# Attention in a fused two-layer block: the factor on the softmax sums moves into the halves of the transposed weights, and the router's logits are read for fifteen tiles at once

## The chip, the cores and the metric

The kernel runs on one core of one Trainium2 chip. The metric is device time in microseconds (us) of one execution; the median over several executions is given, and one further execution is profiled. TensorE (PE in the profile) multiplies matrices and writes into eight PSUM banks of 512 words of 4 bytes per partition; VectorE (DVE), ScalarE (ACT) and GpSimd (POOL) do the elementwise work; SyncE (SP) issues transfers.

## The reference, cut to what matters

Two layers over 2 x 1024 tokens of 256 numbers. Each layer adds a mixing term and then a mixture of eight experts with the best two of them per token. Only the first mixing term and the router behind it are touched here:

```python
q = rmsnorm(einsum('bqd,dhe->bqhe', layernorm(x), Wq), scale_q)   # 16 heads of 64
k = rmsnorm(einsum('bkd,dhe->bkhe', ctx, Wk), scale_k)            # 77 context rows
v = einsum('bkd,dhe->bkhe', ctx, Wv)
attn = softmax(einsum('bqhe,bkhe->bhqk', q / 8, k), axis=-1)
x = x + einsum('bqhe,hed->bqd', einsum('bhqk,bkhe->bqhe', attn, v), Wo) + bo
...
logits = layernorm(x).reshape(T, D) @ router_w                    # 8 experts
probs = softmax(logits); top_p, top_e = top_k(probs, 2)
```

## The kernel before, in words

The 2048 tokens are 16 tiles of 128 (`NT = 16`). Each engine has a program of its own, and semaphores order them. The attention is a software pipeline over steps `s` (0 to 24): in one step each engine serves several tiles at different stages, in an order that is written out by hand in the loops `for s in range(NT + 9)` (for GpSimd L636, ScalarE L834, VectorE L1133, TensorE L1626). Products are made in two halves of 16 bits: a value is stored as a high half and a low half (`_hi`, `_lo`), and the helper `three` (line 1472 is the matmul in `mm`) adds three products.

The path of a tile `i` through the attention:

- TensorE projects the queries (`q_proj`), ScalarE copies the high half and squares (L816, L819), VectorE makes the low half (`q_lo`, L1114).
- TensorE makes the scores of 16 heads x 77 context rows = 1232 columns and the sums of squares (`scores`). VectorE reads the sums of squares (`q_ms`, L1077) and subtracts from each head's scores their maximum (`shift`, L1084 to L1094).
- GpSimd raises the mean squares to the power of -1/2 (`q_rms`, L621) and multiplies the scores by the result (`scale_scores`, L628). ScalarE takes the exponential (`exp`, L824).
- VectorE sums the exponentials of each head (`sums`, L1101), takes the reciprocal (L1103) and multiplies it by `PS` = 1024 (L1104). GpSimd multiplies the exponentials by that (`norm_weights`, L633). One further column (`NS`) of the buffers `pb` holds the constant `PS`; it carries the bias `bo`.
- TensorE transposes the weights in three groups of 4, 4 and 2 blocks of 128 columns (`weights_t`, L1595); ScalarE copies each group into its high half (`pt_hi`, L831), VectorE subtracts for the low half (`pt_lo`, L1109); TensorE multiplies by the projected values (`attn`), and VectorE adds the result to the residual (`add_attn`, L1119) and takes its statistics (L996 to L1000).
- GpSimd makes the reciprocal deviation (`rstd`, L607 and L608), ScalarE the normed row (L754, L766), VectorE its low half (`norm_lo`, L987), a transfer or TensorE turns it, and TensorE makes the router's logits, 8 columns (`logits`). VectorE reads them into `lg` (L1126).

`LOG` is one place of eight columns in bank 5, so TensorE may write the next tile's logits only when VectorE has read the last ones (semaphore `logits_read`). Bank 5 also holds the last heads' scores and the sums of squares. `q_ms` therefore waits for the logits of tile `i - 6`, and `logits` on TensorE waits for `scores_shifted`.

Beside this, each step from 6 on splits one chunk of expert weights: ScalarE the high half (L734, for every second chunk L737 too), and for every second chunk GpSimd the low half (`split_lo`, L599), for the others VectorE (L1068). From step 17 on, no new tiles enter and the pipeline drains; then `route(0)` sorts the tokens by expert (L1208 on).

Of the kernel before, what the change touches and what calls it, by code (L numbers as in the profile page):

```python
# [7 lines left out]
ALU = mybir.AluOpType  # L8
ACT = mybir.ActivationFunctionType
AX = mybir.AxisListType  # L10

P = 128
# [51 lines left out]
def build(nc, x, ctx_t, wq, wk, wv, scale_q, scale_k, wo, bo, rw0, w_in0, b_in0, w_out0, b_out0,  # L64
          cw1_t, cw2_t, cb, rw1_t, rb1, w1_t, b1, w2_t, b2, out):
    T, D = x.shape
    DC = D // P
    NT = T // P
# [7 lines left out]
    NS = NH * L  # L76
    KC = math.ceil(NS / P)
    E = rw0.shape[1]
# [5 lines left out]
    WS = 64.0  # L84
    PS = 1024.0
# [8 lines left out]
    with ExitStack() as ctx:  # L94
# [5 lines left out]
        def sem(name):  # L100
            if name not in sems:
                sems[name] = ctx.enter_context(nc.semaphore(name))
            return sems[name]
# [15 lines left out]
        bank = [PSUM[:, i, :] for i in range(8)]  # L119
# [7 lines left out]
        pb2, at = carve(W1R, at, [KC * P], F32)  # L127
# [21 lines left out]
        pb01, at = carve(W2R, at, [2, KC * P], F32)  # L149
# [3 lines left out]
        rs, at = carve(W2R, at, [2, NH], F32)  # L153
        pt, _ = carve(SLR, 0, [2, 2, KC, P], F16)
# [26 lines left out]
        rws = sb("rws", [P, 2, 2, DC, E], F16)  # L181
# [11 lines left out]
        lg = sb("lg", [P, NT, E], F32)  # L193
# [22 lines left out]
        for store, src in ((wb_in, w_in0), (wb_out, w_out0)):  # L216
            v = store.rearrange("p (e s n) -> p e s n", s=2, n=per)
            g = CH // per
# [100 lines left out]
        NG = len(groups)  # L319
        score_banks = PSUM[:, 3:6, 0:6 * L].rearrange("p b (h k) -> p b h k", k=L)  # L320
        SSQ = bank[5][:, 320:320 + NH]
        LOG = [bank[5][:, 400:400 + E]] * 2
        LOG1 = [bank[4][:, 400:400 + E], bank[5][:, 400:400 + E]]
        q_ps = PSUM[:, 1:3, :].rearrange("p b (j t) -> p (b j) t", t=P)
        o_ps = bank[0][:, 0:D]
# [209 lines left out]
        def _(pool):  # L535
# [37 lines left out]
            link(g.memset(mv[:, 0, :, :], 1.0))  # L573
            link(g.memset(pb01[:, :, NS:KC * P], 0.0))
            link(g.memset(pb2[:, NS:KC * P], 0.0))
            g.memset(pb2[:, NS:NS + 1], PS)
            g.memset(pb01[:, :, NS:NS + 1], PS)
            link(g.memset(ones[:, :], 1.0))
            g.memset(ones8[:, :], 1.0)
            link(g.memset(rounding[:, :, :], 0.0))  # L580
# [145 lines left out]
        def _(act):  # L726
# [99 lines left out]
            def pt_hi(i, n):  # L826
                a, b = groups[n]
                act.wait_ge(sem("weights_tr"), NG * i + n + 1)
                if i >= 2:
                    act.wait_ge(sem("attn_done"), i - 1)  # L830
                s_.activation(pt[:, i % 2, 0, a:b, :], bank[6 + (NG * i + n) % 2][:, 0:(b - a) * P].rearrange(  # L831
                    "p (c t) -> p c t", t=P), ACT.Copy).then_inc(sem("pt_hi"), 1)

            for s in range(NT + 9):  # L834
                if 0 <= s - 2 < NT:
# [113 lines left out]
        def _(dve):  # L949
# [3 lines left out]
            def link(ins):  # L953

                chain[0] += 1
                ins.then_inc(sem("dve_chain"), 1)
                dve.wait_ge(sem("dve_chain"), chain[0])
# [139 lines left out]
            def sums(i):  # L1097
                dve.wait_ge(sem("exp_done"), i + 1)
                if i >= 2:
                    dve.wait_ge(sem("weights_ready"), i - 1)  # L1100
                link(v.tensor_reduce(rs[:, i % 2, :], pb[i % 3][:, 0:NS].rearrange("p (h k) -> p h k", k=L), axis=AX.X,  # L1101
                                     op=ALU.add))
                link(v.reciprocal(rs[:, i % 2, :], rs[:, i % 2, :]))  # L1103
                v.tensor_scalar(rs[:, i % 2, :], rs[:, i % 2, :], PS, None, ALU.mult).then_inc(sem("row_sums"), 1)  # L1104

            def pt_lo(i, n):
                a, b = groups[n]
                dve.wait_ge(sem("pt_hi"), NG * i + n + 1)
                v.tensor_tensor(pt[:, i % 2, 1, a:b, :], bank[6 + (NG * i + n) % 2][:, 0:(b - a) * P].rearrange(  # L1109
                    "p (c t) -> p c t", t=P), pt[:, i % 2, 0, a:b, :], ALU.subtract).then_inc(sem("pt_lo"), 1)  # L1110

            def q_lo(i):
                dve.wait_ge(sem("q_sq"), i + 1)
# [9 lines left out]
            def logits(layer, i):  # L1123
                dve.wait_ge(sem("logits_done"), NT * layer + i + 1)
                if layer == 0:
                    v.tensor_scalar(lg[:, i, :], LOG[i % 2], 1.0 / WS, None, ALU.mult).then_inc(sem("logits_read"), 1)  # L1126
                else:
                    if i == 0:
                        dve.wait_ge(sem("rb_loaded"), 16)
                    v.scalar_tensor_tensor(out=lg[:, i, :], in0=LOG1[i % 2], scalar=1.0 / WS, in1=rbb[:, :],  # L1130
                                           op0=ALU.mult, op1=ALU.add).then_inc(sem("logits_read"), 1)

            for s in range(NT + 9):  # L1133
                if 0 <= s - 2 < NT:
                    q_lo(s - 2)
                for n in vw_at(s - 1)[::2]:
                    vw_lo(n)
                if s == VW_STEPS:
                    mean_bias()
                if 0 <= s - 6 < NT:  # L1140
                    add_attn(s - 6)
                if 2 <= s < 6:
                    x_stats(range(3 * s - 2, 3 * s + 1))
                if 0 <= s - 6 < NT:
                    stats(ln1, s - 6)
                if 0 <= s - 5 < LEAD:
                    pt_lo(s - 5, 0)
                    pt_lo(s - 5, 1)
                if 0 <= s - 4 < LEAD + 1:
                    sums(s - 4)  # L1150
                if 0 <= s - 5 < NT:
                    pt_lo(s - 5, 2)
                if 0 <= s - 2 < NT:
                    q_ms(s - 2)
                if 0 <= s - 8 < NT:
                    logits(0, s - 8)
                if 0 <= s - 2 < NT:
                    shift(s - 2)
                if s == 0:
                    split_lo(0)  # L1160
                    split_lo(1)
                if 2 <= s < NT:
                    norm_lo(ln0, s)
                if s == 0:
                    norm_lo(ln0, 1)
                if LEAD < s - 3 < NT:
                    sums(s - 3)
                if 0 <= s - 6 < NT:
                    norm_lo(ln1, s - 6)
                if LEAD <= s - 4 < NT:  # L1170
                    pt_lo(s - 4, 0)
                    pt_lo(s - 4, 1)
                if s == 0:
                    k_norm()
                    k_lo()
                if s == 2:
                    mean()
                if s == 3:
                    split_lo(3)
                if 0 <= s - 6 < NT and (PRE + s - 6) % 2:  # L1180
                    split_lo(PRE + s - 6)

            def route(layer):
# [12 lines left out]
                cand, masked = cut(3), cut(4)  # L1196
                hot = hot_of(layer)
                counts = r[:, 1216:1216 + 64]
                dve.wait_ge(sem("logits_read"), NT * (layer + 1))
                if layer == 0:  # L1200
                    dve.wait_ge(sem("consts_ready"), 1)
                cur = lg[:, :, :]
# [265 lines left out]
        def _(pe):  # L1468
# [5 lines left out]
            def three(o, ah, al, bh, bl, first, last):  # L1474

                mm(o, ah, bh, first, False)
                mm(o, ah, bl, False, False)
                return mm(o, al, bh, False, last)
# [86 lines left out]
            def scores(i):  # L1565
                pe.wait_ge(sem("q_lo"), i + 1)
                if i == 0:
                    pe.wait_ge(sem("kb_ready"), 2)
                if i >= 1:
                    pe.wait_ge(sem("scores_shifted"), i)  # L1570
                if i >= 7:
                    pe.wait_ge(sem("logits_read"), i - 6)
                b = i // (NT // NB)
                for j in range(NP):
                    kh = kbh[:, j, b].rearrange("p a k -> p (a k)")
                    kl = kbl[:, j, b].rearrange("p a k -> p (a k)")
                    last = three(bank[3 + j // 3][:, PW * (j % 3):PW * (j % 3 + 1)], qh[:, j, :], ql[:, j, :], kh, kl,
                                 True, True)
                    if j == NP - 1:
                        last.then_inc(sem("scores_done"), 1)  # L1580

                    last = mm(SSQ[:, 2 * j:2 * j + 2], qsq[:, j, :], head_sum[:, 0, 0:2], True, True)
                last.then_inc(sem("ssq_done"), 1)
# [25 lines left out]
            def logits(layer, o, i):  # L1609
                if o.n == 1 and i < BY_PE:  # L1610
                    pe.wait_ge(*norm_turned(o, i))
                else:
                    pe.wait_ge(o.cols, i + 1 - (BY_PE if o.n == 1 else 0))
                if i == 0:
                    pe.wait_ge(sem("chunk_lo0"), PRE // 2)
                    pe.wait_ge(sem("chunk_lo1"), PRE // 2)
                if i >= 1 + layer:
                    pe.wait_ge(sem("logits_read"), NT * layer + i - layer)
                if layer == 0:
                    pe.wait_ge(sem("scores_shifted"), min(NT, i + 6))  # L1620
                for dc in range(DC):
                    last = three((LOG1 if layer else LOG)[i % 2], o.xT[:, i % 2, dc, :], o.xT[:, i % 2, DC + dc, :], rws[:, 0, layer, dc, :],
                                 rws[:, 1, layer, dc, :], dc == 0, dc == DC - 1)
                last.then_inc(sem("logits_done"), 1)

# [226 lines left out]
```

## Time and profile before

| | |
|---|---|
| median of 3 runs | 656.78 us (653.52 to 656.86) |
| the profiled execution, its own time | 655.47 us |
| its span, first to last instruction | 653.7 us |
| PE busy | 535.4 us (82%) |
| DVE busy | 523.3 us (80%) |
| POOL busy | 378.4 us (58%) |
| ACT busy | 363.3 us (56%) |
| granted TensorE clock, mean | 0.929 of full |

The shares are means over stages with different limits. The attention pipeline that the change touches takes the time from 22 to 239 us; from 96 to 206 us it repeats itself in pairs of steps of some 22.05 us. "L12" is line 12 of the kernel; an idle time is put down to the instruction that ended last before the wait was over.

### The profile page before, as it was taken

How to read it: one execution, taken by the hardware profiler on the slowest of the kernel's cores; microseconds unless marked ns; L12 is line 12 of the kernel's file. 1: busy time of each engine (PE TensorE's matmuls, PEld its weight loads, DVE VectorE, ACT ScalarE, POOL GpSimd, SP SyncE). 2: the span in 40 equal slices, each digit the busy share in tenths (PEclk: the TensorE clock that was granted, in tenths of full speed). 3: DMA queues.
4: the chain of work that ended last, by engine and by line, in shares of the span. 5: the costliest groups of instructions: out<-in, count | busy, mean ns of one | idle time of the engine just before them, and what ended most of it. 6: DMA issues, size and time to landing. Idle time of an engine off the chain costs nothing.

```text
span 653.7 us, 17775 instructions
## 1 busy us (share of the span) xinstructions
PE 535.4 (82%) x6478; PEld 480.1 (73%) x6478; DVE 523.3 (80%) x1068; ACT 363.3 (56%) x576; POOL 378.4 (58%) x302
## 2 busy tenths in 40 slices
PE   5899999999997734999951655299999999999991
PEld 5898898889897532877731444179999999999991
DVE  4877899999999867799976898767788777887761
ACT  3735486766674643799853687335444444444431
POOL 8157598898889424766217884054555465554332
PEclk9989999999998877899985799589999999999997
DMA  8700213232221353898653542545444544454422
GB/s 298 165 11 17 75 58 86 86 87 86 82 90 49 114 182 133 244 292 269 207 163 111 170 113 65 154 91 59 75 74 79 79 75 78 78 81 75 62 26 25
DMA packets 74229, 71.30 MB, mean 109 GB/s; under 512 B 44257, under 2 KB 64482, under 8 KB 73890
## 3 DMA queue, kind: packets, MB, share of 16 engines
q1 hardware_dynamic: 63250, 50.59, 27.3%
q0 software_dynamic: 10896, 19.58, 16.2%
q8 instruction: 56, 0.92, 0.6%
q14 instruction: 27, 0.22, 0.1%
HBM read 44.83 MB, written 16.53 MB: 94 GB/s over the span
## 4 chain that ended last, share of the span: by engine, by line
PE 41%; DVE 24%; POOL 12%; issue 9%; ACT 6%; DMA 5%; DVEq 1%; POOLq 0%; SPq 0%; ACTq 0%
PE banks L1472 40%; POOL heads L621 3%; POOL rv L614 2%; POOL w_region L628 2%; POOL w_region L633 2%; DVE w_region L1114 2%; DVE slot_region L1109 2%; DMA out<-slot_region,lg 2%; DVE w_region L1101 2%; DMA wb_region<-sorted_y,slots 2%; ACT slot_region L880 1%; PE banks L1691 1%; DVE heads L1084 1%; DVE w_region L1091 1%; ACT w_region L886 1%
## 5 line engine op out<-in xcount | busy, mean ns | idle before, releaser
L1472 PE MATMUL banks<-w_region,wb_region 128*128 (+1 forms) x1000 | 119.3, 277 | 10.1 <-DMA wb_region<-wk 7.2
L710 POOL DMA_INDIRECT out<-slot_region,lg x39 | 66.4, 1703 | 97.8 <-ACT slot_region L932 57.5
L1472 PE MATMUL banks<-w_region 128*128 128x128 f16 (+5 forms) x1484 | 108.5, 230 | 13.4 <-DVE w_region L1114 8.0
L1472 PEld LDWEIGHTS banks<-w_region 128*128 128x128 f16 (+3 forms) x1484 | 103.4, 124 | 18.6 <-DVE w_region L1114 11.6
L1472 PEld LDWEIGHTS banks<-w_region,wb_region 128*128 128x128 f16 (+1 forms) x1000 | 100.2, 106 | 20.6 <-issue 10.7
L1472 PE MATMUL banks<-slot_region,staging 128*128 128x128 f16 x1872 | 110.9, 220 | 0.9 <-ACT slot_region L880 0.7
L1472 PEld LDWEIGHTS banks<-slot_region,staging 128*128 128x128 f16 x1872 | 107.5, 98 | 2.2 <-ACT slot_region L880 0.9
L886 ACT ACTIVATE wb_region<-wb_region 128x1024 f32<-128x1024 f32 x39 | 41.3, 1058 | 90.5 <-DVE wb_region L1315 90.5
L1306 DVE COPY staging<-w_region 128x2048 f16 x78 | 57.3, 737 | 40.8 <-PE banks L1472 40.0
L666 POOL DMA_INDIRECT slot_region<-normed_rows,index x39 | 46.3, 1187 | 36.2 <-DVE index L1280 16.7
L666 POOL DMA_INDIRECT slot_region<-gated_rows,index x39 | 43.3, 1110 | 28.1 <-DVE index L1280 16.5
L1472 PE MATMUL banks<-w_region,slot_region 128*128 128x256 f16 x480 | 56.6, 277 | 1.9 <-DVE slot_region L1109 1.9
L1472 PEld LDWEIGHTS banks<-w_region,slot_region 128*128 128x128 f16 x480 | 47.2, 100 | 8.0 <-DVE slot_region L1109 2.0
L1472 PE MATMUL banks<-wb_region,w_region 128*128 (+1 forms) x302 | 49.3, 302 | 1.3 <-DVE w_region L1053 0.8
L697 POOL DMA_INDIRECT wb_region<-sorted_y,slots x32 | 32.1, 1004 | 30.0 <-DMA sorted_y<-slot_region 22.0
L621 POOL TENSOR_TENSOR heads<-heads,neghalf 128x16 f32<-128x16 f32 x16 | 47.7, 2980 | 2.0 <-DVE heads L1077 2.0
L1315 DVE SCALAR_TENSOR_TENSOR wb_region<-banks,b_s 128x1024 f32<-128x1024 f32 x39 | 47.2, 1210 | 1.5 <-PE banks L1472 1.5
L1322 DVE TENSOR_TENSOR wb_region<-wb_region 128x1024 f16<-128x1024 f32 x39 | 47.2, 1211 | 0.9 <-ACT wb_region L895 0.9
L633 POOL TENSOR_TENSOR w_region<-w_region 128x1232 f32<-128x1232 f32 x16 | 36.1, 2259 | 14.2 <-DVE w_region L1104 13.6
L831 ACT ACTIVATE slot_region<-banks 128x512 f16<-128x512 f32 (+1 forms) x48 | 23.5, 521 | 31.7 <-PE banks L1595 31.7
L895 ACT ACTIVATE wb_region<-wb_region 128x1024 f16<-128x1024 f32 x39 | 40.6, 1042 | 0.1
L628 POOL TENSOR_TENSOR w_region<-w_region,heads 128x1232 f32<-128x1232 f32 x16 | 38.5, 2405 | 1.3
(230 smaller groups left out, 1037.8 us busy)
## 6 DMA issues: line engine op xcount, KB each, us to landing
staging<-w_t SPq DMA_DIRECT2D x24, 512.0 KB, 4.5
sorted_y<-slot_region SPq DMA_DIRECT2D x39, 128.0 KB, 4.4
w_region<-w_t SPq DMA_DIRECT2D x8, 512.0 KB
x_res<-x SPq DMA_DIRECT2D x4, 512.0 KB, 8.3
staging<-w_in SPq DMA_DIRECT2D x4, 512.0 KB, 4.0
normed_rows<-w_region SPq DMA_DIRECT2D x16, 128.0 KB, 1.9
staging<-w_out SPq DMA_DIRECT2D x4, 512.0 KB, 3.8
gated_rows<-wb_region SPq DMA_DIRECT2D x16, 128.0 KB, 2.5
```

The costliest lines, as they stand in the source:

```text
L621: link(g.tensor_tensor(v, v, neghalf[:, 0:1].to_broadcast([P, NH]), ALU.pow))
L628: g.tensor_tensor(p_rows(i), p_rows(i), rq[:, i % 2, :, None].to_broadcast([P, NH, L]), ALU.mult).then_inc(sem("scores_scaled"), 1)
L633: g.tensor_tensor(p_rows(i), p_rows(i), rs[:, i % 2, :, None].to_broadcast([P, NH, L]), ALU.mult).then_inc(sem("weights_ready"), 1)
L666: g.indirect_dma_start(out=m.rows[:, j % m.RING, a, :].bitcast((F16, U32)[layer]), out_offset=None, in_=rows_dram[layer], in_offset=bass.I ...
L697: g.indirect_dma_start(out=ring[:, i % n, c, :], out_offset=None, in_=y_dram, in_offset=bass.IndirectOffsetOnAxis(ap=slots[:, i, c:c + 1], ...
L710: g.indirect_dma_start(out=out, out_offset=bass.IndirectOffsetOnAxis(ap=back[:, j:j + 1], axis=0), in_=m.y[:, j % m.YB, 0, :], in_offset=N ...
L886: s_.activation(v, v, ACT.Gelu_apprx_tanh).then_inc(sem("gelu"), 1)
L895: s_.activation(m.hh[:, j % 2], v, ACT.Copy).then_inc(sem("h_hi"), 1)
L1306: v.tensor_copy(w_slot[:, :, half], src[:, :, half]).then_inc(sem("slot_weights"), 1)
L1315: v.scalar_tensor_tensor(out=m.g[:, j % 2], in0=hidden(m, j), scalar=1.0 / WS, in1=bias[:, :, None].to_broadcast([P, m.HC, m.SW]), op0=ALU ...
L1322: v.tensor_tensor(m.hl[:, j % 2], m.g[:, j % 2], m.hh[:, j % 2], ALU.subtract).then_inc(sem("h_lo"), 1)
L1472: return t.matmul(o, a, b, start=start, stop=stop)
```

## The change

The factor `PS` leaves the row sums and the constant column, and both halves of the transposed weights take it in: the copy of the high half gets a scale, and the subtraction of the low half becomes one instruction with a multiplication in front. The logits of each tile of the first layer get their own eight columns of bank 5 (384 to 511); VectorE reads tiles 0 to 14 in one instruction and tile 15 in another. TensorE's waits for `logits_read` go with it, but for one ahead of tile 15, and the counts that `route` waits for are changed. The second layer's logits are handled as before.

```diff
-        LOG = [bank[5][:, 400:400 + E]] * 2
+        LOG = [bank[5][:, 384 + E * i:384 + E * (i + 1)] for i in range(NT)]
...
-            g.memset(pb2[:, NS:NS + 1], PS)
-            g.memset(pb01[:, :, NS:NS + 1], PS)
+            g.memset(pb2[:, NS:NS + 1], 1.0)
+            g.memset(pb01[:, :, NS:NS + 1], 1.0)
...
                 s_.activation(pt[:, i % 2, 0, a:b, :], bank[6 + (NG * i + n) % 2][:, 0:(b - a) * P].rearrange(
-                    "p (c t) -> p c t", t=P), ACT.Copy).then_inc(sem("pt_hi"), 1)
+                    "p (c t) -> p c t", t=P), ACT.Copy, scale=PS).then_inc(sem("pt_hi"), 1)
...
-                link(v.reciprocal(rs[:, i % 2, :], rs[:, i % 2, :]))
-                v.tensor_scalar(rs[:, i % 2, :], rs[:, i % 2, :], PS, None, ALU.mult).then_inc(sem("row_sums"), 1)
+                v.reciprocal(rs[:, i % 2, :], rs[:, i % 2, :]).then_inc(sem("row_sums"), 1)
...
-                v.tensor_tensor(pt[:, i % 2, 1, a:b, :], bank[6 + (NG * i + n) % 2][:, 0:(b - a) * P].rearrange(
-                    "p (c t) -> p c t", t=P), pt[:, i % 2, 0, a:b, :], ALU.subtract).then_inc(sem("pt_lo"), 1)
+                v.scalar_tensor_tensor(out=pt[:, i % 2, 1, a:b, :], in0=bank[6 + (NG * i + n) % 2][
+                    :, 0:(b - a) * P].rearrange("p (c t) -> p c t", t=P), scalar=PS, in1=pt[:, i % 2, 0, a:b, :],
+                    op0=ALU.mult, op1=ALU.subtract).then_inc(sem("pt_lo"), 1)
...
                 if layer == 0:
-                    v.tensor_scalar(lg[:, i, :], LOG[i % 2], 1.0 / WS, None, ALU.mult).then_inc(sem("logits_read"), 1)
+                    n = slice(0, NT - 1) if i == NT - 2 else slice(i, NT)
+                    v.tensor_scalar(lg[:, n, :], bank[5][:, 384:384 + NT * E].rearrange(
+                        "p (t e) -> p t e", e=E)[:, n, :], 1.0 / WS, None, ALU.mult).then_inc(sem("logits_read"), 1)
...
-                if 0 <= s - 8 < NT:
+                if NT - 2 <= s - 8 < NT:
                     logits(0, s - 8)
...
-                dve.wait_ge(sem("logits_read"), NT * (layer + 1))
+                dve.wait_ge(sem("logits_read"), 2 + NT * layer)
...
-                if i >= 7:
-                    pe.wait_ge(sem("logits_read"), i - 6)
...
-                if i >= 1 + layer:
-                    pe.wait_ge(sem("logits_read"), NT * layer + i - layer)
+                if layer == 1 and i >= 2:
+                    pe.wait_ge(sem("logits_read"), 2 + i - 1)
+                if layer == 0 and i == NT - 1:
+                    pe.wait_ge(sem("logits_read"), 1)
```

## Rows read from the trace of the kernel before

**Rows 1.** Windows: length; busy (count) of PE, PEld, DVE, ACT, POOL; PEclk, DMA share, GB/s.
```profile
96.00:206.00 110.00, 101.92 (x1295) 96.25 (x1292) 103.38 (x194) 74.36 (x113) 95.62 (x56) 1.00 0.30 84
206.00:239.00 33.00, 22.61 (x195) 18.82 (x195) 24.73 (x49) 16.94 (x28) 17.44 (x15) 0.86 0.32 96
```

**Rows 2.** Chain that ended last: start us, us, what (one pair and neighbours).
```profile
83.16 2.25 POOL w_region L633
...
139.01 0.07 DVE lg L1126
...
148.74 0.26 DVE w_region L1103
...
149.02 0.19 DVE w_region L1104
...
149.28 2.25 POOL w_region L633
...
159.03 0.02 ACT w_region L824
...
193.41 2.25 POOL w_region L633
```

**Rows 3.** Timeline of DVE, same pair: start us, us, instruction, idle before it.
```profile
142.62 1.22 DVE L1068 SCALAR_TENSOR_TENSOR wb_region<-staging,wb_region 128x1024 f16<-128x1024 f32 x1
...
159.69 0.21 DVE L1104 TENSOR_SCALAR w_region<-w_region 128x16 f32<-128x16 f32 x1
160.57 0.43 DVE L1109 TENSOR_TENSOR slot_region<-banks,slot_region 128x256 f16<-128x256 f32 x1 [0.66 <-ACT slot_region L831]
```

**Rows 4.** Timeline of POOL, same pair.
```profile
137.93 2.25 POOL L633 TENSOR_TENSOR w_region<-w_region 128x1232 f32<-128x1232 f32 x1
...
143.11 2.83 POOL L628 TENSOR_TENSOR w_region<-w_region,heads 128x1232 f32<-128x1232 f32 x1
...
159.61 0.26 POOL L608 TENSOR_SCALAR rv<-mv,rv 128x1 f32<-128x1 f32 x1
159.99 2.24 POOL L633 TENSOR_TENSOR w_region<-w_region 128x1232 f32<-128x1232 f32 x1
```

**Rows 5.** Groups by form, DVE and ACT: busy, mean ns of one.
```profile
L1109 DVE TENSOR_TENSOR slot_region<-banks,slot_region 128x512 f16<-128x512 f32 x32 | 20.5, 680 | 0.1
L1053 DVE SCALAR_TENSOR_TENSOR w_region<-banks,w_region 128x512 f16<-128x512 f32 x10 | 6.5, 685 | 3.1 <-ACT w_region L795 3.1
...
L831 ACT ACTIVATE slot_region<-banks 128x512 f16<-128x512 f32 x32 | 17.4, 593 | 15.0 <-PE banks L1595 15.0
L795 ACT ACTIVATE w_region<-banks 128x512 f16<-128x512 f32 x4 | 2.4, 599 | 4.0 <-PE banks L1472 4.0
```

**Rows 6.** Timelines of DVE and PE at the first tiles.
```profile
73.84 0.17 DVE L1104 TENSOR_SCALAR w_region<-w_region 128x16 f32<-128x16 f32 x1
...
78.76 0.41 DVE L1119 SCALAR_TENSOR_TENSOR x_res<-banks,x_res 128x256 f32<-128x256 f32 x1
...
75.17 3.44 PE L1472 MATMUL banks<-w_region,slot_region 128*128 128x256 f16 x30
```

**Rows 7.** Timelines of DVE and POOL while the pipeline drains.
```profile
209.88 1.54 DVE L1104 TENSOR_SCALAR w_region<-w_region 128x16 f32<-128x16 f32 x1
211.33 0.41 DVE L987 TENSOR_TENSOR w_region<-w_region 128x256 f16<-128x256 f32 x1
...
231.49 1.26 DVE L987 TENSOR_TENSOR w_region<-w_region 128x256 f16<-128x256 f32 x1 [1.71 <-ACT w_region L766]
...
238.16 0.16 DVE L1126 TENSOR_SCALAR lg<-banks 128x8 f32<-128x8 f32 x1
...
239.04 0.29 DVE L1208 TENSOR_REDUCE w_region<-lg 128x16 f32<-128x128 f32 x1
...
209.13 2.25 POOL L628 TENSOR_TENSOR w_region<-w_region,heads 128x1232 f32<-128x1232 f32 x1
...
230.33 2.13 POOL L599 TENSOR_TENSOR w_region<-staging,w_region 128x1024 f16<-128x1024 f32 x1
```

More of the change, by code:

```diff
@@ L1621, in logits @@
                 for dc in range(DC):
-                    last = three((LOG1 if layer else LOG)[i % 2], o.xT[:, i % 2, dc, :], o.xT[:, i % 2, DC + dc, :], rws[:, 0, layer, dc, :],
+                    last = three(LOG1[i % 2] if layer else LOG[i], o.xT[:, i % 2, dc, :], o.xT[:, i % 2, DC + dc, :], rws[:, 0, layer, dc, :],
                                  rws[:, 1, layer, dc, :], dc == 0, dc == DC - 1)
```

## The prediction, made before the changed kernel was run

> **What bounds the kernel now.** I read the windows first, to see which engine is full in the stretch that the change touches. In the steady part of the attention, 96 to 206 us, VectorE is busy for 103.4 of 110 us, TensorE for 101.9 and GpSimd for 95.6 [rows 1]. No engine is quite full, so what sets the pace is a loop through several of them, and the chain of waits has to name it. It shows the same pair of steps again and again: six handovers to GpSimd's L633 from 83.16 to 193.41, so five turns of 22.05 us [rows 2]. One turn is: VectorE finishes the row sums; GpSimd starts `norm_weights` (L633) 0.07 us later and works almost without a gap (a weight chunk, the power, `scale_scores`) until ScalarE can start the exponential at 159.03, 9.75 us after its own start; ScalarE takes the exponential and then, queued behind it, `pt_hi` of the last group; VectorE, idle for 0.66 us, takes `pt_lo` (160.57) and works through 10.7 us of its own list to the row sums of the next tile but one [rows 2, 3]. The reader should see that of two steps only one handover of row sums is on this path. The other (L1104 at 159.69) releases GpSimd at 159.99, just as L608 has ended there anyway (159.87), and VectorE then idles [rows 3, 4].
>
> **The change, part by part.**
>
> *The multiplication by PS behind the reciprocal (16 times).* On the chain the reciprocal ends at 149.00 and the multiplication at 149.21, and GpSimd follows 0.07 later [rows 2]. With the increment on the reciprocal, GpSimd starts 0.21 us earlier. VectorE itself is free 0.28 us earlier (148.74 to 149.02), but after this handover it has slack: 0.66 us ahead of the next `pt_lo` [rows 3]. Six handovers of this kind are on the chain: 6 x 0.21 = 1.26 us. Ahead of them one more lies on VectorE's own path, at 73.84; of its 0.28 us only about 0.1 can be used, since `add_attn` at 78.76 would then wait for the attention product, whose matmuls start at 75.17 and take 3.44, to 78.61 [rows 6]. I take 0.1 (between 0 and 0.28).
>
> *The reads of the logits (14 of 16 go).* Each costs VectorE 0.07 us on the chain [rows 2], since the next instruction overlaps its latency. The chain passes one in each pair from 117 us on: four by the last handover, 4 x 0.07 = 0.28 us. A fifth, at 205, is worth nothing: behind it VectorE meets GpSimd's L628, which ends at 211.38 by GpSimd's own queue [rows 7]. VectorE does not become free of TensorE's logits: `q_ms` stands in front of the removed read and keeps its wait for `logits_done`. TensorE's two removed waits are worth nothing either. In VectorE's order the read of a tile came before the `shift` that `scores` and `logits` go on waiting for, so they never ended last.
>
> *The two halves.* No row has `pt_lo` in its new form, but the same operation with the same operands exists: from a bank and a 16-bit tile, 128x512, 685 ns against 680 for the subtraction [rows 5]. For the copy with a factor there is 599 against 593 ns [rows 5]. One turn of the loop holds two wide and one narrow `pt_lo` and one `pt_hi`: about 0.016 us, in six turns 0.1 us lost. The bounds are 0 and, if the small differences were twice as large, 0.2. The constant in column `NS` costs nothing: two memsets with another value.
>
> *The drain, 206 to 239 us.* L1104 takes 1.54 us at 209.88, because GpSimd's L628 (209.13 to 211.38) is running; L987 behind it starts at 211.33 [rows 7]. One might book 1.4 us of gain here. I book 0: L987 itself stretches from 0.41 to 1.26 us at 231.49, under GpSimd's L599 (230.33 to 232.46) [rows 7], so it will inherit the wait and end at 211.7 as now, and GpSimd could not start L633 before 211.38 in any case. The Trainium skill says this too (SBUF — State Buffer, "Who interferes with whom"): a VectorE instruction in a two-port mode, or with two SBUF inputs against a GpSimd instruction that reads SBUF, blocks completely behind it. By that rule the wait passes from one to the other; were only the tensor_scalar subject to it, the sum would be 1.4 us better. The trace agrees with the rule, by the 1.26 us.
>
> *The read of fifteen tiles.* 120 columns cost about what L1208 does with 128, 0.29 us, against 0.16 for eight [rows 7]. It stands at 238.16, and TensorE's logits of the last tile now wait for it: 0 to 0.13 us, I take 0.05. Against that I set 0.05 us for the drain (L987 no longer behind L1104; between 0 and 0.1).
>
> *Sum.* 0.1 + 1.26 + 0.28 - 0.1 - 0.05 + 0.05 = 1.54, so 1.5 us gained. A pair of steps should go from 22.05 to 21.77 us (0.21 + 0.07 less). What is late next: the other loop, through GpSimd twice. From L633 at 149.28 to the end of L608 are 10.59 us; L633 to the end of L628 takes 8.01 (137.93 to 145.94 [rows 4]); exponential, sum and reciprocal about 3.1 more: 21.7 us. It comes within 0.1 us of the new pace, but still allows it. Beyond 239 us nothing changes, and the later stages move forward as they are.
>
> The profiled execution took 655.47 us, so its like would take 654.0. It lies 1.3 us under the median of the three runs (656.78); against that median the same gain gives **655.3 us**.
>
> **The rivals.**
>
> *A: VectorE is the real bound.* It is 94% busy. If every removed instruction counted in full, the gain would be 16 x 0.28 + 14 x 0.07 = 5.5 us, 651.3 us. Against it: the idle 0.66 us in each pair, and the second loop of 21.7 us.
>
> *B: nothing is left of it.* The second loop is nearly as long as the first, and in it L608's end, not the row sums, holds GpSimd. If my estimate of it is 0.3 us too short, or if the stages behind the attention wait for weights on their way in, the time stays at 656.8 us. For it speaks how close the numbers are; against it, that the chain never takes this loop and that the chunks arrive in time for ScalarE in the steady part.
>
> *C: slower, by a changed order at VectorE's and GpSimd's meeting.* In every pair VectorE's L1068 starts at 142.62, GpSimd's L628 at 143.11 and is stretched to 2.83 us from 2.25 [rows 3, 4]. If L628 came first, L1068 would wait until about 145.36, and `q_lo`, queued behind it, and TensorE's scores with it: 2.7 us for a pair. In five pairs that makes 13.5 - 1.5 = 12 us, 668.8 us; from two pairs on (5.4 - 1.5 = 3.9) it is measurably slower. It decides once VectorE comes 0.49 us later against GpSimd than now. I reckon both move forward by the same 0.07 us at this point, so the lead stays. The same section of the Trainium skill has it that the order of issue decides who blocks; whether it turns is what this rival is about.
>
> **How the numbers follow.** About 0.5% (3.3 us) can be told from no change by a measurement of this kernel: the runs before spread over 3.3 us. Chances: the forecast 0.62, A 0.13, B 0.19, C 0.06. The range reaches to A on one side, 651.2, and on the other past B by the spread of the last sum, 657.5. Faster by over 0.5% is A and those outcomes of the forecast in which the median comes to lie low in the spread (0.07): 0.20. Slower by over 0.5%: C and a little of B, 0.07. Within 0.5%: 0.73.
>
> **What would show it right or wrong.** In the steady part, pairs of L633 handovers 21.8 us apart (A: under 21.5; B: 22.0; C: above 24, with L1068 of over 3 us). `pt_lo` within 10 ns of now. GpSimd's start 0.07 us behind the reciprocal's end. At about 208 us, L987 with 1.5 to 1.9 us instead of L1104 with 1.54. The forecast would be wrong if the pairs fell out of step (a stretched L1068 or L987 in steady steps), or if the drain after 206 us, where the granted clock averages 0.86 [rows 1], went another way: TensorE's pieces there are long enough for a few tenths of clock to cost a microsecond or two either way.

## The result, and the profile after

The changed kernel takes 655.03 us (median of 20 runs, 649.75 to 658.04) against 656.82 us (20 runs, 653.52 to 658.83). The ratio is 0.9962 with a 95% interval of 0.9944 to 0.998: faster by some 0.4%, within the 0.5% that a measurement of this kernel can hardly tell from nothing. Two later measurements on other chips gave 0.9947 [0.9921, 0.9972] and 0.9967 [0.9941, 0.9993]. Weighted by their intervals, the three ratios together mean 2.7 us less (an estimate: 1.8 to 3.5). The forecast was 655.3 us.

The profiled execution took 650.09 us, 4.9 us less than the median of its kernel, and lies 5.4 us under the profile of before. The pages first:

```profile
span 648.3 us, 17745 instructions
PE 537.5 (83%) x6478; PEld 481.8 (74%) x6478; DVE 519.1 (80%) x1038; ACT 363.1 (56%) x576; POOL 381.7 (59%) x302
```

VectorE has 30 instructions less: 16 multiplications and 14 reads. The chain of waits of the changed kernel (start us, us, what) at one handover of row sums and the next ones, answers to [rows 2]:

```profile
148.32 0.26 DVE w_region L1103
148.58 0.07 issue
148.66 2.25 POOL w_region L633
...
170.44 2.25 POOL w_region L633
...
192.22 2.25 POOL w_region L633
```

GpSimd follows the reciprocal's end by 0.07 us, and the handovers stand 21.78 us apart (148.66 to 170.44, and 21.78 again to 192.22). The forecast was 21.77.

The timeline of VectorE of the same kernel (start, duration, instruction, idle before it) shows where its earlier time goes; line 1108 is the new `pt_lo`, line 1127 the read of the logits. It answers to [rows 3] and [rows 7]:

```profile
148.32 0.25 DVE L1103 RECIPROCAL w_region<-w_region 128x16 f32<-128x16 f32 x1
...
153.99 1.22 DVE L1114 TENSOR_TENSOR w_region<-banks,w_region 128x1024 f16<-128x1024 f32 x1 [0.36 <-ACT w_region L819]
...
208.33 0.25 DVE L1103 RECIPROCAL w_region<-w_region 128x16 f32<-128x16 f32 x1
208.50 1.98 DVE L987 TENSOR_TENSOR w_region<-w_region 128x256 f16<-128x256 f32 x1
...
210.40 1.27 DVE L1108 SCALAR_TENSOR_TENSOR slot_region<-banks,slot_region 128x512 f16<-128x512 f32 x2
...
235.61 0.27 DVE L1127 TENSOR_SCALAR lg<-banks 128x120 f32<-128x120 f32 x1
236.32 0.17 DVE L1127 TENSOR_SCALAR lg<-banks 128x8 f32<-128x8 f32 x1 [0.44 <-PE banks L1474]
```

In the steady part what VectorE saves beyond the chain becomes a longer wait (0.36 us in front of `q_lo` where it was 0.15). In the drain L987 stands where L1104 stood and takes 1.98 us. The timeline of GpSimd beside it:

```profile
85.53 2.13 POOL L599 TENSOR_TENSOR wb_region<-staging,wb_region 128x1024 f16<-128x1024 f32 x1 [0.23 <-ACT staging L737]
...
142.73 2.79 POOL L628 TENSOR_TENSOR w_region<-w_region,heads 128x1232 f32<-128x1232 f32 x1
...
207.95 2.25 POOL L628 TENSOR_TENSOR w_region<-w_region,heads 128x1232 f32<-128x1232 f32 x1
210.15 2.43 POOL L633 TENSOR_TENSOR w_region<-w_region 128x1232 f32<-128x1232 f32 x1
...
249.72 1.95 POOL L666 DMA_INDIRECT slot_region<-normed_rows,index  x1 [16.73 <-DVE index L1282]
```

The last steady handover lies at 192.22 us (before: 193.41 [rows 2]), the next L633 of the drain at 210.15 (before: 211.49), and the first gather of layer 0, where the attention and the routing are over, at 249.72 (before: 252.24). Of the 5.4 us between the two profiles 1.2 come from the steady part, 1.3 from the drain, and 2.9 from behind the first gather, where nothing was changed. So the profiles differ by more than the change; the experiments separate the two.

### The profile page after: what moved, and what is told of

Read it like the earlier page. It is cut to its first block, busy times and chain, and to the rows that moved or that the text cites. A ratio compares the mean times of both kernels' runs of the same rounds, so it can differ in the third digit from the quotient of the medians.

```text
span 648.3 us, 17745 instructions
## 1 busy us (share of the span) xinstructions
PE 537.5 (83%) x6478; PEld 481.8 (74%) x6478; DVE 519.1 (80%) x1038; ACT 363.1 (56%) x576; POOL 381.7 (59%) x302
## 4 chain that ended last, share of the span: by engine, by line
PE 43%; DVE 24%; POOL 12%; issue 9%; ACT 6%; DMA 4%; DVEq 1%; POOLq 0%; SPq 0%; ACTq 0%
PE banks L1474 41%; POOL heads L621 3%; POOL rv L614 3%; POOL w_region L628 2%; POOL w_region L633 2%; DMA out<-slot_region,lg 2%; DVE w_region L1114 2%; DVE slot_region L1108 2%; DVE w_region L1101 1%; DVE w_region L987 1%; ACT slot_region L880 1%; PE banks L1693 1%; DVE heads L1084 1%; DVE w_region L1317 1%; POOL wb_region L697 1%
## 5 line engine op out<-in xcount | busy, mean ns | idle before, releaser
L666 POOL DMA_INDIRECT slot_region<-normed_rows,index x39 | 50.7, 1300 | 30.0 <-DVE index L1282 16.7
L666 POOL DMA_INDIRECT slot_region<-gated_rows,index x39 | 41.6, 1067 | 28.1 <-DVE index L1282 16.6
L697 POOL DMA_INDIRECT wb_region<-sorted_y,slots x32 | 32.1, 1004 | 29.9 <-DMA sorted_y<-slot_region 21.9
L633 POOL TENSOR_TENSOR w_region<-w_region 128x1232 f32<-128x1232 f32 x16 | 36.3, 2268 | 12.1 <-DVE w_region L1103 11.7
L628 POOL TENSOR_TENSOR w_region<-w_region,heads 128x1232 f32<-128x1232 f32 x16 | 38.5, 2407 | 1.3
```

Of the source, the lines that this page charges most:

```text
L628: g.tensor_tensor(p_rows(i), p_rows(i), rq[:, i % 2, :, None].to_broadcast([P, NH, L]), ALU.mult).then_inc(sem("scores_scaled"), 1)
L633: g.tensor_tensor(p_rows(i), p_rows(i), rs[:, i % 2, :, None].to_broadcast([P, NH, L]), ALU.mult).then_inc(sem("weights_ready"), 1)
L666: g.indirect_dma_start(out=m.rows[:, j % m.RING, a, :].bitcast((F16, U32)[layer]), out_offset=None, in_=rows_dram[layer], in_offset=bass.I ...
L697: g.indirect_dma_start(out=ring[:, i % n, c, :], out_offset=None, in_=y_dram, in_offset=bass.IndirectOffsetOnAxis(ap=slots[:, i, c:c + 1], ...
```

## The experiments

Each ratio is to the kernel before on the same chip.

**The changed kernel again (twice).** No edit.

> The changed kernel once more, for a second profile of it. The first one lies 5.4 us under the profile of before, and only 2.5 of these stand at the first gather of layer 0 (252.24 against 249.72 us). Theory (the gain of the change is what the attention shows, the rest is scatter of one execution): the first gather starts at 249.7 to 251.0 us again, the pairs of steps take 21.78 us again, and the time behind the first gather scatters, so that this profile need not lie 5 us under before. Rival (an earlier attention moves the later stages into a better order): the stretch from the first gather to the first gather of results is 85.9 us again, not 87.8, and the whole profile about 650 us again.

> The changed kernel a third time, as the measure for the three beside it on the same chip: 655 us, ratio to before 0.996 (0.9962 and 0.9947 so far), pairs of 21.78 us. One profile more for the scatter: the first gather between 249.7 and 251.6 us.

Measured: 655.04 us, ratio 0.9947 [0.9921, 0.9972], and 655.48 us, 0.9967 [0.9941, 0.9993]. The pairs are 21.78 us in both. The profiled executions took 654.33 and 655.09 us. The first gather came at 251.53 and 252.62 us; the second is outside what I expected. That execution was 1.3 us late from the attention's first tiles on: its handover at 106.43 us was at 105.10 in the first profile. TensorE's matmuls of one attention product in the drain (tile 13), 30 of 256 columns, are where two of the executions part. First the changed kernel's first profile, then the first repeat:

```profile
206.82 4.95 PE L1474 MATMUL banks<-w_region,slot_region 128*128 128x256 f16 x30
...
215.74 3.44 PE L1474 MATMUL banks<-w_region,slot_region 128*128 128x256 f16 x30
```

```profile
207.07 4.89 PE L1474 MATMUL banks<-w_region,slot_region 128*128 128x256 f16 x30
215.99 5.11 PE L1474 MATMUL banks<-w_region,slot_region 128*128 128x256 f16 x30
```

Windows of the same two executions (length; busy of PE, PEld, DVE, ACT, POOL; granted clock, DMA share, GB/s), in the same order:

```profile
215.00:218.00 3.00, 2.75 (x25) 2.52 (x26) 2.82 (x4) 2.55 (x5) 2.90 (x4) 1.00 0.46 162
218.00:221.00 3.00, 2.15 (x23) 1.74 (x21) 2.85 (x8) 1.33 (x2) 2.63 (x2) 1.00 0.35 93
```

```profile
215.00:218.00 3.00, 2.50 (x18) 2.10 (x19) 2.82 (x5) 2.59 (x5) 2.71 (x3) 0.81 0.51 175
218.00:221.00 3.00, 3.00 (x19) 2.27 (x18) 1.67 (x3) 0.16 (x1) 2.57 (x2) 0.62 0.34 93
```

The same program, and the product of tile 13 takes 3.44 us at the full clock (granted 1.00) or 5.11 us with a granted clock of 0.81 and 0.62. From the last steady handover to the first gather it is 57.50 us in the first profile, 59.07 and 59.06 in the repeats, 58.83 before. So most of the 1.3 us that the first profile had won in the drain is this scatter.

From the first gather to the first gather of results (L697) the three profiles of the changed kernel show 85.9, 85.9 and 86.6 us, against 87.8 in the one of before. The change is not what shortens it: seven more profiles below hold the whole change and show 85.4 to 87.7 us there, and the kernel with the doubled multiplication, which removes nothing, shows 87.1. From the first gather to the end it is 398.6 us in the first profile and 401.1 and 400.7 in the repeats, 401.5 before. So the rival of the first repeat (a better order behind the attention) finds no support, and its whole of 650 us did not come again.

**The factor alone.** The kernel before with the five edits on `PS`:

```diff
-                link(v.reciprocal(rs[:, i % 2, :], rs[:, i % 2, :]))
-                v.tensor_scalar(rs[:, i % 2, :], rs[:, i % 2, :], PS, None, ALU.mult).then_inc(sem("row_sums"), 1)
+                v.reciprocal(rs[:, i % 2, :], rs[:, i % 2, :]).then_inc(sem("row_sums"), 1)
...
+                    "p (c t) -> p c t", t=P), ACT.Copy, scale=PS).then_inc(sem("pt_hi"), 1)
...
+                    op0=ALU.mult, op1=ALU.subtract).then_inc(sem("pt_lo"), 1)
```

> The kernel before with the factor moved into the halves, the logits read tile by tile as before. Theory: a pair of steps 22.05 - 0.21 = 21.84 us; the handover to GpSimd stands 0.07 us behind the reciprocal's end; the last steady handover at about 192.5 us; time 0.2% under before. Rival (VectorE itself is the bound): 0.56 us less in each pair, 21.5 us. Rival (nothing is left): 22.0 us.

Measured: 655.47 us, ratio 0.995 [0.9927, 0.9974]. GpSimd's timeline:

```profile
126.70 2.25 POOL L633 TENSOR_TENSOR w_region<-w_region 128x1232 f32<-128x1232 f32 x1 [1.92 <-DVE w_region L1103]
...
192.26 2.25 POOL L633 TENSOR_TENSOR w_region<-w_region 128x1232 f32<-128x1232 f32 x1 [1.92 <-DVE w_region L1103]
```

A pair takes (192.26 - 126.70) / 3 = 21.85 us, as the theory has it (21.84); both rivals, 21.5 and 22.0, fall. The whole was expected 0.2% under before and came out 0.5% under, with an interval of 0.26 to 0.73%: more than the shorter pairs explain. Where the rest comes from is not shown.

**The logits alone.** The kernel before with the other edits: `LOG` with a place for each tile, the read of fifteen, the counts of `logits_read`.

> The kernel before with the logits kept in the bank and read for fifteen tiles at once, the multiplication of the row sums as before. Theory: 0.07 us less in each pair from 117 us on, so 21.98 us for 22.05, and under 0.5 us in all: no difference that can be measured. Rival (the waits of TensorE for the reads did hold it): a gain of more than 0.5 us in the attention, with less idle time of TensorE in front of the scores.

Measured: 656.34 us, ratio 0.9978 [0.9952, 1.0005]: unclear by itself. The handovers, 126.70, 148.69, 170.68 and 192.67 us, are 21.99 us apart (theory 21.98). Removing TensorE's waits brought nothing beside that.

**The cost doubled.** The kernel before with the multiplication in two steps:

```diff
-                v.tensor_scalar(rs[:, i % 2, :], rs[:, i % 2, :], PS, None, ALU.mult).then_inc(sem("row_sums"), 1)
+                link(v.tensor_scalar(rs[:, i % 2, :], rs[:, i % 2, :], PS / 2, None, ALU.mult))
+                v.tensor_scalar(rs[:, i % 2, :], rs[:, i % 2, :], 2.0, None, ALU.mult).then_inc(sem("row_sums"), 1)
```

> The kernel before with the multiplication of the row sums done in two linked steps (512, then 2), so that the suspected cost is doubled. Theory (the small instruction is on the chain once in each pair of steps): 22.05 + 0.28 = 22.33 us a pair, the whole about 1.5 us over before. Rival (it stands beside other work, and what the removal changed was something else): 22.05 us.

Measured: 658.28 us, ratio 1.0027 [1.0003, 1.0051], 1.6 us over before by the medians (expected 1.5). A pair takes 22.27 us (128.23, 150.51, 172.77, 195.04): 0.22 us more than before, where taking one away gave 0.21 less. The chain of this kernel:

```profile
149.75 0.26 DVE w_region L1103
...
150.03 0.19 DVE w_region L1104
...
150.24 0.19 DVE w_region L1105
```

I had added 0.28 us, which is the distance from the reciprocal's start to that of the multiplication behind it (149.75 to 150.03). A further multiplication adds its own distance, 0.21 us (150.03 to 150.24). Rival "beside other work" (22.05) falls.

**VectorE's chunk behind GpSimd's multiplication.** The changed kernel, in VectorE's loop:

```diff
                     q_lo(s - 2)
+                    if s >= 7 and (PRE + s - 7) % 2:
+                        split_lo(PRE + s - 7)
...
-                if 0 <= s - 6 < NT and (PRE + s - 6) % 2:
+                if 0 <= s - 6 < NT and (PRE + s - 6) % 2 and s - 1 >= NT:
                     split_lo(PRE + s - 6)
```

> The changed kernel with VectorE's low half of a weight chunk (every second step) moved behind the low half of the next queries, so that GpSimd's multiplication of the scores is under way when it comes: the order that the prediction named as the way to a slower kernel. Theory (whoever is under way holds the other off to its end): GpSimd's multiplication takes 2.25 us again instead of 2.80, VectorE's chunk over 2 us instead of 1.22, VectorE gets some 1.6 us later in each pair, 23.4 us for 21.78, and the whole is about 1% slower than the changed kernel. Rival (they only share, or VectorE's slack takes it up): 21.8 to 22.3 us a pair.

Measured: 662.25 us, ratio 1.0081 [1.0051, 1.0112] to before. Timelines of VectorE and of GpSimd in this kernel:

```profile
147.25 2.29 DVE L1068 SCALAR_TENSOR_TENSOR wb_region<-staging,wb_region 128x1024 f16<-128x1024 f32 x1
...
146.21 2.25 POOL L628 TENSOR_TENSOR w_region<-w_region,heads 128x1232 f32<-128x1232 f32 x1
```

GpSimd's L628 has its 2.25 us, VectorE's chunk takes 1.07 us more than the 1.22 of the other order, and a pair takes 23.18 us (the mean of four; 130.47 to 153.66 is one), 1.4 more than 21.78 (expected 1.6). Of the other 0.3 us, 0.23 is a wait of `q_lo` for ScalarE at 146.1 us. The whole is 1.2% over the changed kernel's ratio (expected about 1%). This is the meeting of the prediction's rival C made real. It is one place where whole instructions wait, and the order in which they come decides which: with L1068 first, it took 1.22 and L628 2.79. The Trainium skill's rule (SBUF — State Buffer, "Who interferes with whom"), that a VectorE instruction with two SBUF inputs and a GpSimd instruction that reads SBUF hold each other off completely, agrees with both orders to 0.15 us: VectorE's chunk overlaps GpSimd's instruction by 1.21 us and is 1.07 longer, and in the other order GpSimd's overlaps by 0.69 (142.73 to 143.42) and is 0.54 longer.

**GpSimd's chunk behind the multiplication of the scores.** The changed kernel, in GpSimd's loop:

```diff
                     q_rms(s - 3)
                     scale_scores(s - 3)
+                    if s >= 7 and (PRE + s - 7) % 2 == 0:
+                        split_lo(PRE + s - 7)
...
-                if 0 <= s - 6 < NT and (PRE + s - 6) % 2 == 0:
+                if 0 <= s - 6 < NT and (PRE + s - 6) % 2 == 0 and s - 2 >= NT:
                     split_lo(PRE + s - 6)
```

> The changed kernel with GpSimd's low half of a weight chunk (2.13 us, on the chain in every pair) moved behind the multiplication of the scores of the next step. Theory (the chain from the row sums through GpSimd sets the pace, VectorE and TensorE only follow): the chain gets 2.1 us shorter in each pair, until another engine binds; TensorE's own work of a pair is about 20.9 us and VectorE's 20.7, so 20.9 to 21.1 us a pair and 4 to 5 us less in all. Rival (VectorE is the bound at 94% busy): the pair stays within 0.3 us of 21.78, since VectorE loses no instruction. Rival (the chunk now collides with VectorE's instructions on two operands from SBUF, or the next chunk's transfer comes late): 21.8 us or more.

> GpSimd's chunk moved, again: pairs of 21.06 us and a ratio near 0.988, between the 0.984 of its first measurement and the 0.9895 of the kernel with both edits. Nothing near the changed kernel's 0.996 if the shorter chain is what gave it.

Measured: 649.04 us, ratio 0.9844 [0.9807, 0.9882], and 649.09 us, 0.9861 [0.9828, 0.9894], beside the changed kernel's 0.9967 on the same chip. GpSimd's timeline, and the window over four pairs (columns as above), first of this kernel, then of the changed one:

```profile
125.50 2.24 POOL L633 TENSOR_TENSOR w_region<-w_region 128x1232 f32<-128x1232 f32 x1 [1.92 <-DVE w_region L1105]
...
132.90 2.14 POOL L599 TENSOR_TENSOR wb_region<-staging,wb_region 128x1024 f16<-128x1024 f32 x1
...
146.56 2.25 POOL L633 TENSOR_TENSOR w_region<-w_region 128x1232 f32<-128x1232 f32 x1 [1.92 <-DVE w_region L1105]
```

```profile
104.44:188.68 84.24, 83.44 (x1076) 79.13 (x1074) 77.59 (x141) 60.82 (x93) 73.63 (x45) 1.00 0.32 89
```

```profile
105.10:192.22 87.12, 83.72 (x1076) 79.11 (x1074) 81.50 (x141) 60.22 (x93) 76.51 (x45) 1.00 0.30 86
```

A pair takes 21.06 us (expected 20.9 to 21.1). VectorE has not one instruction less than in the changed kernel, and yet four pairs are 2.88 us shorter: it was not the bound. Its busy time even falls by 3.9 us, since L987 no longer waits behind the chunk. Now TensorE is busy for 83.44 of 84.24 us, and the chain of this kernel runs through it for 13.9 of the 21.06 us of a pair, and through ScalarE's copies and VectorE's `q_lo` (L1116 here) for the rest:

```profile
132.12 3.21 PE banks L1476 x40
...
145.72 0.29 PE banks L1597 x2
...
146.04 0.38 ACT slot_region L833
```

That makes TensorE, fed by ScalarE, the likely next bound; no run here tests it.

The median fell by 6.4 us on the same chip (655.48 to 649.09), where I had expected 4 to 5. The profiles show 3.4 us of it at the last steady handover, counted from GpSimd's L563 in front of the second tile's row sums (117.6 us against 121.0), and 0.9 in the drain (58.2 us to the first gather against 59.1 in the repeats). The other 2 us are not located.

**Matmuls for nothing in the drain.** The changed kernel, and the one with the chunk moved, with matmuls whose result nobody reads in TensorE's waits:

```diff
                 if LEAD <= s - 4 < NT:
+                    idle_work((6, 0, 2)[s - 4 - LEAD])
                     weights_t(s - 4, 0)
+                    idle_work((0, 4, 0)[s - 4 - LEAD])
                     weights_t(s - 4, 1)
+                if s - 5 == NT - 1:
+                    idle_work(4)
```

and six more ahead of the last tile's transposition.

> The changed kernel with some matmuls whose result nobody reads (128x128 by 128x512, four to six at a time) in TensorE's waits while the pipeline drains. In the profiles so far the second attention product of the drain took 3.44 us in one execution and 4.4 to 5.1 us in the others, beside a granted clock of a half to three quarters. Theory (that scatter is the clock, which falls while TensorE waits for about 3 us at 202 us): all products of the drain take 3.44 us, the time from the last steady handover to the first gather is at most 57.5 us as in the best profile (58.8 to 60.7 in others), and the median falls by 1 to 2 us. Rival (the drain is set by VectorE and ScalarE, TensorE's clock is beside it): no difference in the median.

> The changed kernel with both: GpSimd's chunk moved behind the multiplication of the scores, and the waits in the drain filled. If the two act in different stretches, as the theory has it, their gains add: the chunk's move alone gave 1.0% over the changed kernel, the filling should give what it gives alone.

> The drain filled, again. If the clock in the drain costs the median 1 to 2 us, the ratio is below the changed kernel's of this call by 0.002 to 0.003; if it is only scatter of some executions, the medians are within 0.001 of each other and the slowest runs are fewer.

> Both edits, again. If the filling adds to the move, its ratio is 0.002 to 0.003 below that of the move alone; the first measurements (0.9895 against 0.9844, on two chips) speak for no gain. I expect the same as the move alone, within 0.002.

Measured: on the changed kernel 653.18 us, 0.9939 [0.9915, 0.9962], and 653.39 us, 0.9927 [0.9898, 0.9957]; with the chunk moved too 649.95 us, 0.9895 [0.9855, 0.9935], and 649.57 us, 0.9869 [0.9837, 0.9902]. Against the changed kernel on the same chip the eight runs of the filled one have a mean 2.2 us lower than its twelve (an estimate from their spread: 0.9 to 3.6). Against the moved chunk alone the filling gives nothing (649.57 to 649.09 us). In the profiles the first product of the drain (4.84 to 4.95 us in the changed kernel) took 3.44 us in all four; the second took 3.79, 5.50, 4.59 and 3.44 us. From the second profile of the filled kernel:

```profile
206.10 3.44 PE L1474 MATMUL banks<-w_region,slot_region 128*128 128x256 f16 x30
211.24 0.44 PE L1595 MATMUL banks<-w_region 128*128 128x128 f32 x2 [1.70 <-DVE slot_region L1108]
...
216.27 5.50 PE L1474 MATMUL banks<-w_region,slot_region 128*128 128x256 f16 x30
```

So the filling holds the clock for the first product: the granted clock is 1.00 from 200 to 212 us in both profiles of the filled kernel, where the changed one had 0.51 and 0.50 in its first profile from 203 to 209. It does not hold it for the second. There TensorE waited 1.70 us at 209.5 us, then 0.93 and 0.6 us, with four matmuls for nothing in between, and the granted clock was 0.81 and 0.78 from 212 to 215 us and 0.62 and 0.50 from 215 to 218; which of these waits does it is not shown. What the faster first product is worth on the chain is nothing: GpSimd's next two handovers come 17.94 and 25.68 us behind the last steady one, as in the changed kernel without filling. The theory that all products would take 3.44 us fell, and so did its 57.5 us from the last steady handover to the first gather: the two profiles show 58.15 and 59.89. The runs of the filled kernel are shorter all the same, and where that time is won stays open.

The version that beats both kernels is the changed one with GpSimd's chunk moved: 649.1 us, 1.4 to 1.6% under before.

## Why the prediction was right, step by step

*What sets the pace.* Right. The chain through GpSimd sets the pair; both single edits, the doubled cost and the moved chunk moved it the way the chain says, by -0.21, -0.07, +0.22 and -0.72 us. Rival A (VectorE is the bound) would have wanted pairs under 21.5 us, and fell with the moved chunk as well.

*The six handovers, 1.26 us, and the 0.1 us ahead of them.* The size per handover was right (0.21), the number was not: five of the six show in the result. The executions do not all reach the attention at the same time, so I count from the start of GpSimd's L563, in front of the row sums of the second tile. First before, then the changed kernel:

```profile
71.07 1.01 POOL L563 TENSOR_TENSOR w_region<-w_region,neghalf 128x4 f32<-128x4 f32 x1 [6.93 <-DVE w_region L982]
```

```profile
71.27 1.01 POOL L563 TENSOR_TENSOR w_region<-w_region,neghalf 128x4 f32<-128x4 f32 x1 [7.14 <-DVE w_region L982]
```

The 0.20 us between them are there already at this line's call at 45.52 and 45.72 us, ahead of any row sums, so the change did not make them. Counted so, the first handover comes 0.31 us earlier (12.09 to 11.78 us), just as the terms had it. But it is lost on the way to the second: there 0.26 us are won (34.09 to 33.83), not 0.52. The chain of the changed kernel shows what took it:

```profile
79.69 3.03 PE banks L1474 x40
82.72 0.29 PE banks L1595 x2
...
83.03 0.38 ACT slot_region L831
...
84.39 1.07 ACT staging L737
...
85.53 1.42 POOL wb_region L599
```

TensorE's transposition is no earlier than before (its start is 11.31 us behind L563 in both), ScalarE's copy and its scaled chunk stand behind it, and GpSimd, ready earlier, waits 0.23 us for the chunk (the row at 85.53 further up), a wait that before did not have. So the prediction followed the path through VectorE and GpSimd at the first tiles and missed the one through TensorE and ScalarE, which was as long. Both repeats and the kernel with the factor alone show the same 0.23 us. The next four pairs won 0.28 us each, 1.13 together. That makes 1.39 us at the last steady handover in all three profiles of the changed kernel (122.34 to 120.95 or 120.96), where the terms up to there had 1.54; the factor alone has 1.08 of it and the logits alone 0.29. In the times as they stand, 193.41 and 192.22, it is 1.19.

*The halves, 0.1 us lost.* They cost nothing. The groups by form of the changed kernel, in the columns of [rows 5]:

```profile
L1108 DVE SCALAR_TENSOR_TENSOR slot_region<-banks,slot_region 128x512 f16<-128x512 f32 x32 | 20.4, 680 | 0.1
...
L831 ACT ACTIVATE slot_region<-banks 128x512 f16<-128x512 f32 x32 | 17.4, 593 | 15.9 <-PE banks L1595 15.9
```

680 and 593 ns, as before to the nanosecond. The 5 and 6 ns were a property of the neighbours that I took them from, not of the operation.

*The drain.* Right that VectorE wins next to nothing at L1104: L987 inherited the wait, with 1.98 us where I had said 1.5 to 1.9, and what stands behind it starts 0.20 us after the end of GpSimd's L628 (210.20 to 210.40) instead of 0.28 (211.38 to 211.66). GpSimd itself wins a little more. Its L633 had waited for L1104's end (211.42) and started at 211.49; now the row sums are ready long before, and it follows L628 at once. From the last steady handover to the next two of the drain it is 17.93 and 25.67 us instead of 18.08 and 25.90, in all three profiles and with the factor alone: 0.23 us, where 0.05 was booked. Not foreseen was how much single executions differ behind that: 57.50 to 59.07 us from the last steady handover to the first gather for one and the same program, and 60.70 with the factor alone, whose drain has three products of over 5 us.

*The read of fifteen tiles.* 0.27 us (expected 0.29), over at 235.88, ahead of TensorE's last logits at 235.98, which waited for ScalarE: 0 of the 0.05 us booked.

*The sum.* 1.54 forecast. The chain shows 1.39 us at the last steady handover and 1.62 at the last handover of the drain, where the terms, without the read, had 1.59. It comes so close because errors cancel: 0.26 us too much at the first handovers, against 0.10 too little for the halves and 0.18 for the drain. That 655.03 lies within 0.3 us of 655.3 is luck too: the medians differ by 1.8 us, but the three ratios together mean 2.7 us (1.8 to 3.5). So the run times have won about 1 us more than the chain shows, and the factor alone says the same (1.3 us on its chain, at least 1.7 by its interval). No profile shows where: behind the first gather, kernels with and without the change do not differ beyond their scatter. The cause stays open.

*Rivals B and C.* B (nothing left) fell, though its mechanism, another wait that takes the gain, did act in the first pair of the five. C did not happen, since VectorE's L1068 kept its lead, but its price was high: I had 2.7 us for a pair where the forced order cost 1.4. The forced order let `q_lo` go first, which C as written did not.

## What to carry to other kernels

In a ring of engines, price a removed instruction by its place in the ring: here 0.28 us of VectorE's time was worth 0.21 us once in two steps and nothing in the other. Look then for the longest piece of the ring that need not be in it: moving one 2.13 us instruction of GpSimd behind the handover it delayed took 6.4 us off the median (655.48 to 649.09), over three times what the whole change did on the same chip (657.39 to 655.48), without removing anything; 4.3 us of it can be pointed at in the profiles. Before booking such a gain at every turn, look for a second path of the same length: here TensorE and ScalarE took back 0.26 us at the first tiles. And compare points inside the profile (the last steady handover, the first gather), counted from a point ahead of the change, before comparing spans; here the spans differed by 5.4 us and the chain by 1.6.

## What the runs showed that I had not expected

Doubling the small linked multiplication lengthened the chain by 0.21 us a pair, its own start-to-start distance, and not by the 0.28 us of the reciprocal in front of it. An instruction that waits behind GpSimd hands that wait to its successor when it is removed: L987 went from 0.41 to 1.98 us. The granted clock in the drain differed between executions of one program (the same thirty matmuls in 3.44 or 5.11 us), while in the steady part, from the handover near 106 us to the one near 193, all of them kept the same 21.78 us. And a gain of about 1 us that the run times show and the chain does not.
